# The last four steps of a gated linear-attention kernel: two PSUM banks for attention, scores behind attention, and the last tile finished on VectorE

## What was changed

Within the last four steps, attention of steps 4 and 6 goes to bank `pG` and that of steps 5 and 7 stays in `pY`, so each waits for the `gated` of two steps before. TensorE makes the scores of the next step right behind attention, then the state, the sum of squares and, last, the output of the step before. ScalarE, VectorE and GpSimd have new orders for steps 5 to 7. After step 7 VectorE makes the last remainder `yl`, the last tile has `acc * g + x` prepared in `acc` ahead of the last output, and the output is finished from PSUM by one multiplication and one addition on VectorE.

```diff
+        def y_bank(s, last):
+            return pG if last and s >= CU and s % 2 == 0 else pY
```

In the list of TensorE:

```diff
+                    if last and s >= CU:
+                        if s == CU:
+                            scores(t, s, u)
+                        attention(t, s, K + s, u, y_bank(s, last),
+                                  (v_gc, after(T + 2 * CU - 1)) if s == CU else (v_yg, after(t - 2)))
+                        if s < CH - 1:
+                            scores(t + 1, s + 1, u)
+                        if s < KEPT:
+                            chunk_state(K + s, s, u)
+                        sum_squares(t)
+                        output(t - 1, None)
+                        continue
```

In the list of ScalarE:

```diff
+                    if last and s > CU:
+                        scores_hi(t)
+                        rms(t - 1)
+                        if nxt:
+                            exp_cum(t + 1, s + 1, T)
+                        if s < KEPT:
+                            weighted_hi(K + s)
+                        if nxt:
+                            next_decay(t + 1, s + 1, G)
+                        y_hi(t - 1)
+                        y_square(t, y_bank(s, last))
+                        continue
```

In the list of VectorE:

```diff
+            def squares_lo(t):
+                dve.wait_ge(a_y2, after(t)); dve.wait_ge(a_y2h, after(t))
+                minus(sl[:, :], pZ[:, :], sh[:, :]).then_inc(v_y2l, 1)
+
+            def prepared_tile(j, c):
+
+                k = j * CH + c
+                a = acc[:, c * 512:(c + 1) * 512]
+                dve.wait_ge(v_acc, after(ALL_STEPS - CH - 1)); dve.wait_ge(fin_in[k % 2], (k // 2 + 1) * 32)
+                tt(a, a, fg[k % 2][:, :], ALU.mult).then_inc(fin_p, 1)
+                dve.wait_ge(fin_p, 1)
+                tt(a, a, fx[k % 2][:, :], ALU.add).then_inc(fin_p, 1)
+
+            def last_tile(j, c):
+
+                k = j * CH + c
+                q = fg[k % 2][:, :]
+                dve.wait_ge(pe_o, after(ALL_STEPS - 1)); dve.wait_ge(fin_p, 2)
+                tt(q, pO[:, :], q, ALU.mult).then_inc(fin_p, 1)
+                dve.wait_ge(fin_p, 3)
+                tt(q, q, acc[:, c * 512:(c + 1) * 512], ALU.add).then_inc(fin_a, 1)
...
+                    if last and s > CU:
+                        decayed_scores(t, s)
+                        scores_lo(t)
+                        state(K + s - 1, s - 1)
+                        if s < KEPT:
+                            weighted_values(K + s, s, U + s // CU)
+                        gated(t - 1, y_bank(s - 1, last))
+                        if s < KEPT:
+                            weighted_lo(K + s)
+                        product(j, s - 2)
+                        squares_lo(t)
+                        if s < CH - 1:
+                            accumulate(t - 1, s - 1, False)
+                        continue
...
                 if last:
-                    gated(T + CH - 1)
+                    prepared_tile(j, CH - 1)
+                    gated(T + CH - 1, y_bank(CH - 1, last))
+                    dve.wait_ge(a_yh, after(T + CH - 1))
+                    minus(yl[:, :], yw[:, :], yh[:, :]).then_inc(g_yl, 1)
+                    accumulate(T + CH - 2, CH - 2, False)
+                    product(j, CH - 2)
...
-            product(BATCH - 1, CH - 2)
-            accumulate(ALL_STEPS - 1, CH - 1, False)
-            product(BATCH - 1, CH - 1)
+            dve.wait_ge(fin_a, after(TILES - 2))
+            last_tile(BATCH - 1, CH - 1)
```

In the list of GpSimd:

```diff
+                    if last and s > CU and nxt:
+                        mask(t + 1, s + 1, T)
                     if not (first and s == 0):
                         y_lo(t - 1)
...
-                    if nxt:
+                    if nxt and not (last and s > CU):
                         mask(t + 1, s + 1, T)
...
                 if last:
                     gated_rms(T + CH - 1, CH - 1)
-                    y_lo(T + CH - 1)
+                    finish(j, CH - 2)
...
-            finish(BATCH - 1, CH - 2)
-            finish(BATCH - 1, CH - 1)
```

More of the change, by code:

```diff
@@ L253, in build @@
             sem("gl_" + n) for n in ("ax", "ax_hi", "ax_lo", "pe", "z", "clamp", "exp", "ln", "sigm", "gated")]
-        fin_m, fin_a = sem("fin_mul"), sem("fin_add")
+        fin_m, fin_a, fin_p = sem("fin_mul"), sem("fin_add"), sem("fin_last")
         block = ctx.enter_context(nc.Block())
@@ L549, in values_transpose, with attention @@
                 last.then_inc(pe_vt, 1)
-            def attention(t, s, k, u):
+            def attention(t, s, k, u, pY, free):
                 pe.wait_ge(a_dh, after(t)); pe.wait_ge(v_dl, after(t))
@@ L554, in attention @@
                     pe.wait_ge(a_v, after(u)); pe.wait_ge(v_vl, after(u))
-                pe.wait_ge(v_yg, after(t - 1))
+                pe.wait_ge(*free)
                 intra = mm3(pY[:, :], chunk(vh, s), chunk(vl, s), dech[:, :], decl[:, :], True, s == 0)
@@ L620, in steps @@
                         scores(t, s, u)
-                    attention(t, s, K + s, u)
+                    attention(t, s, K + s, u, pY, (v_yg, after(t - 1)))
                     if ahead:
@@ L813, in scores_hi, with y_square @@
                 f(dech[:, :], pS[:, :], ACT.Copy).then_inc(a_dh, 1)
-            def y_square(t):
+            def y_square(t, pY):
                 act.wait_ge(pe_y, after(t))
@@ L913, in steps @@
                             w_hi(G, N, m, k)
-                    y_square(t)
+                    y_square(t, y_bank(s, last))
                     if nxt:
@@ L1132, in state, with gated @@
                 last.then_inc(v_st, 1)
-            def gated(t):
+            def gated(t, pY):
                 dve.wait_ge(g_t, after(t))
@@ L1184, in steps @@
                     if not (first and s == 0):
-                        gated(t - 1)
+                        gated(t - 1, pY)
                     scores_lo(t)
@@ L1201, in steps @@
                             nc.vector.memset(acc[:, (CH - 1) * 512:CH * 512], 0.0)
-                    dve.wait_ge(a_y2, after(t)); dve.wait_ge(a_y2h, after(t))
-                    minus(sl[:, :], pZ[:, :], sh[:, :]).then_inc(v_y2l, 1)
+                    squares_lo(t)
                     if look:
```

## What the kernel has to compute

```python
G = jnp.cumsum(gc, axis=-1)
scores = jnp.einsum('bhnid,bhnjd->bhnij', qc, kc)
decay = jnp.where(causal, jnp.exp(G[..., :, None] - G[..., None, :]), 0.0)
y_intra = jnp.einsum('bhnij,bhnjd->bhnid', scores * decay, xc)
...
y_inter = jnp.einsum('bhnid,bhnde->bhnie', qc * jnp.exp(G)[..., None], prev)
y = (y_intra + y_inter)
rms = jnp.sqrt(jnp.mean(jnp.square(y), axis=-1, keepdims=True) + RMS_EPS)
y = y / rms * gnorm_w
y = y * (gate * jax.nn.sigmoid(gate))
s = y.reshape(B, L, H * D) @ Wo.T
...
x = x + s * g
```

## Where the time went without the edit

| what | value |
|---|---|
| median of three runs | 1870.38 us |
| the profiled execution's own time, and its span | 1869.88 us, 1868.0 us |
| busy over the span: PE, DVE, ACT, POOL | 97%, 69%, 66%, 71% |
| TensorE busy of 1800 to 1812 us (with projections), granted clock | 12.00 of 12.00 us, 1.00 |
| TensorE busy of 1818 to 1829 us, granted clock | 8.20 of 11.00 us, 0.99 |
| TensorE busy of 1829 to 1838.5 us, granted clock | 6.70 of 9.50 us, 0.83 |
| TensorE busy of 1838.5 to 1849 us, granted clock | 7.70 of 10.50 us, 0.99 |
| TensorE busy of 1849 to 1868 us, granted clock | 8.20 of 19.00 us, 0.77 |

### One profiled run, no edit

One profiled execution on the slowest core, in us unless ns is written; L12 is line 12 of the kernel. 1 busy time (PEld: TensorE's weight loads), 2 busy tenths in 40 slices (PEclk: granted clock), 3 DMA queues, 4 the chain that ended last, 5 costly groups with the idle time before them and its releaser, 6 DMA issues. The chain is left out here.

```text
span 1868.0 us, 29193 instructions
## 1 busy us (share of the span) xinstructions
PE 1812.8 (97%) x8264; PEld 1449.7 (78%) x8264; DVE 1296.1 (69%) x2515; ACT 1236.7 (66%) x2396; POOL 1322.8 (71%) x1072
## 2 busy tenths in 40 slices
PE   5998999999999999999999999999999999999995
PEld 4776888878787878888787788878888887878774
DVE  5575677767766776767677767776667676766674
ACT  4565766677666767676666666766676767666663
POOL 2345767777776767777788877777776777767674
PEclk9999999999999999999999999999999999999998
DMA  7322212121111112121343211121121212111112
GB/s 232 113 91 69 62 46 63 43 71 39 62 56 51 59 48 63 33 79 39 131 141 101 79 57 57 41 66 52 51 67 40 67 30 82 39 62 56 51 62 85
DMA packets 69596, 127.69 MB, mean 68 GB/s; under 512 B 7504, under 2 KB 8096, under 8 KB 69536
## 3 DMA queue, kind: packets, MB, share of 16 engines
q1 hardware_dynamic: 68880, 125.33, 21.2%
q0 software_dynamic: 656, 1.64, 0.3%
HBM read 114.10 MB, written 12.85 MB: 68 GB/s over the span
## 5 line engine op out<-in xcount | busy, mean ns | idle before, releaser
L482 PE MATMUL pO<-wh,yq 128*128 128x512 f32 (+1 forms) x1032 | 347.7, 397 | 5.6 <-POOL yq L1418 5.6
L1418 POOL TENSOR_TENSOR yq<-yw,yq 128x512 fp32r<-128x512 f32 x128 | 208.9, 1632 | 152.0 <-ACT yq L780 147.8
L1413 POOL TENSOR_TENSOR yw<-yw,s 128x512 f32<-128x512 f32 x128 | 164.9, 1288 | 187.2 <-ACT yw L780 187.1
L1428 POOL TENSOR_TENSOR wl<-raw,wh 128x512 fp32r<-128x512 f32 x214 | 272.9, 1299 | 0.0
L1071 DVE SCALAR_TENSOR_TENSOR pS<-pS,scal,dec 128x128 f32<-128x128 f32 x512 | 144.9, 352 | 166.9 <-PE pS L482 135.5
L482 PE MATMUL pQ<-xh,wh 128*128 128x512 f32 x512 | 249.9, 488 | 0.0
L482 PEld LDWEIGHTS pO<-wh,yq 128*128 128x128 f32 (+1 forms) x1032 | 194.9, 189 | 52.0 <-issue 6.0
L482 PE MATMUL pG<-xh,wh 128*128 128x512 f32 x512 | 212.2, 415 | 0.0
L482 PE MATMUL pO<-wl,yq 128*128 128x512 f32 x512 | 203.1, 397 | 0.0
L482 PE MATMUL pG<-xh,wl 128*128 128x512 f32 x512 | 202.5, 396 | 0.0
L482 PE MATMUL pG<-xl,wh 128*128 128x512 f32 x512 | 200.8, 392 | 0.0
(11 more groups left out here) (201 smaller groups left out, 4458.4 us busy)
## 6 DMA issues: line engine op xcount, KB each, us to landing
raw<-wstream SPq DMA_DIRECT2D x224, 256.0 KB, 2.9
gb<-decay_rows SPq DMA_DIRECT2D x128, 256.0 KB, 3.2
acc<-x SPq DMA_DIRECT2D x16, 256.0 KB, 8.4
fg<-gate_layer SPq DMA_DIRECT2D x16, 256.0 KB, 3.3
fx<-x SPq DMA_DIRECT2D x16, 256.0 KB, 3.4
out<-fg SPq DMA_DIRECT2D x16, 256.0 KB, 2.1
x_hi<-xh SPq DMA_DIRECT2D x2, 1024.0 KB, 4.9
x_lo<-xl SPq DMA_DIRECT2D x2, 1024.0 KB, 7.4
```

The source lines that it names most:

```text
L482: return nc.tensor.matmul(o, l, r, start=start, stop=stop)
L1413: tt(heads(yw[:, :]), heads(yw[:, :]), chunk_of(s_v, s), ALU.mult).then_inc(g_t, 1)
L1418: tt(yl[:, :], yw[:, :], yh[:, :].bitcast(F32), ALU.subtract).then_inc(g_yl, 1)
L1428: tt(slab(wl, k), part(raw, slot), slab(wh, k).bitcast(F32), ALU.subtract).then_inc(w_lo_done, 1)
```

## A guess before measuring

A chain across four engines was taken to set the pace in the last four steps: 5.6 (two steps) + 1.1 (step 4) - 1.0 (tail) = 5.7 us slower, low clock perhaps adding 1 to 3; 1876.0 us, range 1871.0 to 1880.5.

## Timing with the edit

New time over old: 1.0052, so slower.

The changed kernel takes 1879.05 us (median of five runs, 1878.38 to 1880.61) against 1869.81 us for the kernel before in the same comparison: ratio 1.0052, 95% interval 1.0041 to 1.0063. It is 9.2 us slower.

What follows compares the result with a forecast made beforehand.

Steps and rivals of the forecast that it cites:

- the tail: From `decayed_scores(7)` to the last addition's end: 20.6 us instead of 21.6 with the last output at low clock, 18.3 at high clock.
- This part of the prediction: Steps 5 to 7: VectorE keeps `accumulate(t-1)` ahead of `decayed_scores(t+1)`, so early scores go unused; two steps cost 26.0 instead of 20.4.
- The step: One new step, counted from the end of `sum_squares`, through output, accumulation, scores, root, mask, decay and squares: about 13.0 us.
- the way into step 5: Step 4 passes on `decayed_scores(5)` about 1.1 us later, because it now waits for output 3 and its accumulation.
- the mask and the decay, ahead of the squares: ScalarE's order makes root, mask (0.63 us) and decay (1.27) stand before `y_square`, where before only attention did.
- The sum of squares: TensorE puts `output(t-1)` behind `sum_squares(t)`, so `sum_squares` (0.46 us) joins the loop.
- the root of step 7: In the tail: step 7's root no longer stands behind an output of 3 us, named as a gain.
- The remainder's move to VectorE: In the tail: the last remainder moves from GpSimd (1.26 us) to VectorE (0.69).
- the one exchange that the prediction names: In the tail: the last GpSimd addition of 1.26 us becomes one of 0.69.
- The last output: End of the kernel: at low clock as before, 5.46 us; if it runs fast, the kernel is 3.4 slower instead of 5.7.
- low-clock stretches: TensorE idles more; stretches such as 3 us of attention where 1.7 is usual may add 1 to 3 us.
- The case against: Attention overlapping the previous tile's normalisation hides decay and mask: steps 8.5 us, time 1864; faster by over 0.2% got 0.09.

## Looking back

### Why the prediction was right in its direction and wrong about the tail

**Main cause.** The change makes scores early and gives attention a second bank, but VectorE, which works in the order of its list, still adds the previous output before it takes the next scores, and TensorE now makes that output last in the step. So the output (3.0 us) and its accumulation stand in one chain with everything up to the next squares. With VectorE's accumulation put one step later, and nothing else, the kernel went from 1879.05 to 1868.14 us and the step from 13.3 to 9.0 us. This part of the prediction was right and was shown.

**The step.** Forecast 13.0 us, from lengths of the kernel before put into the new order; measured 13.30 and 13.31. The two steps lost 6.2 us instead of 5.6, the way into step 5 lost 1.16 instead of 1.1. That the mask and the decay, ahead of the squares, belong to the chain was right as well: with the decay behind the squares one step took 12.3 us, another 12.8, though the kernel's 1878.65 us alone would not show it. The prediction says that before the change only attention stood ahead of the squares. In ScalarE's list the root and `y_hi` did too; new is that the decay stands there, and that root and mask come so late that it has to wait for them. GpSimd's mask took 1.09 instead of 0.63 us, but beside it ran a second chain of nearly the same length, which the prediction left out: state, weighted values and their high part on VectorE and ScalarE; both reach the decay within 0.1 us of each other (high part started at 1828.59, decay at 1829.08, mask's end at 1829.04).

**The sum of squares.** The prediction said that TensorE's new order puts it in the loop. With output ahead of it, one step took 12.4 us, another 13.8 with a slow output, and the kernel 1879.76 us. So this order is a small part, about 1 us a step, and the accumulation the large one.

**The step that failed.** The prediction said that the tail, from `decayed_scores(7)` to the end of the last addition, gains 1.0 us: it priced the shorter remainder and finish, and took the preparation of the last tile as free. The tail lost 2.53. VectorE prepares the tile ahead of the last `gated`, and the `x` that this needs had not been loaded: that load follows the store of the tile two before from the same buffer. The product that `gated` needs was ready at 1861.82 us, the load let VectorE go on at 1864.12, the preparation took 1.3, and `gated` started at 1865.45. With the preparation moved beside the last output the kernel took 1875.69 us instead of 1879.05; on top of the later accumulation it brought 1864.66 instead of 1868.14. The tail itself came down from 24.2 to 21.4 us: 2.8 of the 3.6 us came back, since `y_hi` then waited for output 6.

**Luck in the tail.** Taking the 3.6 us of this wait from the 24.2 of the tail leaves 20.6, which is the number forecast for it, but its parts are others. The prediction has a gain because the root of step 7 no longer stands behind an output. The root came later instead: 8.85 us after `decayed_scores(7)` against 7.86 before, because `y_hi` of step 6, which waited 2.17 us for `gated`, now stands ahead of the squares of step 7. With the new tail but the old order of steps it was 7.85 us. The remainder's move to VectorE brought nothing here, since accumulation 6 now stands between it and the last output: from the end of `y_hi` to the output it is 1.47 us against 1.44 before. The finish from PSUM brought 1.34 us (1.41 instead of 2.75), more than the 0.57 of the one exchange that the prediction names. The last output took 4.69 us at a granted clock of 0.63 against 5.46 at 0.52, where the forecast had 5.46 again. These parts (1.0 lost, 1.3 and 0.8 gained) come to the 1.0 us of the forecast by chance.

**The clock.** One to three microseconds were set aside for low-clock stretches, outside the sum. They occurred (the last eight products of attention 5 took 1.96 us instead of 1.05, scores 6 took 1.90 instead of 1.02, and the granted clock from attention 5 to 1833 us was 0.75), but behind them ScalarE was not free yet, so they cost nothing there. The likeliest value, 1876.0, was 3 us short: the tail missed by 3.5 us, the steps and the way into step 5 by 0.65, and the profiled execution had come to step 4 1.05 us earlier than that of the kernel before, ahead of all that the change affects.

**The case against.** The prediction named steps of 8.5 us and 1864 us as the other way out, because attention would hide the decay and the mask. The numbers nearly came once the accumulation had moved (steps of 9.0 us) and the tail was mended as well (1864.66 us), but not for that reason: in those steps mask, decay, `y_hi` and squares still follow one another, and the next decayed scores wait for the last of them. A gain was there, behind two places in VectorE's list. What the decay costs in those shorter steps no run shows.

The Trainium skill, "Perfetto Trace Analysis", section Matmuls, advises that independent matmul groups rotate through PSUM banks, so that reading one overlaps the next. The traces agree that this is possible: with the accumulation later, attention 5 started at 1824.48 us in one bank, and `gated(4)` read the other at 1826.31. But the kernel that had the second bank and the accumulation in its old place lost 9.2 us. No run has the second bank alone.

### What to carry to other kernels

When work is made available earlier on one engine, walk down the list of the engine that takes it: an operation ahead of it that waits for something late cancels the gain, and can put the late thing into the loop. Before an operation that "only prepares" is set ahead of one on the critical path, look up when its inputs land; here the load of a tile came only after the store two tiles before, from the same buffer. Price a reordering by going once around the loop with the measured lengths, the tail included with its loads. And when a total comes out as forecast, compare its parts: once the wait for the load is taken out of this tail, the misses in its other parts cancel.

### What the runs showed of the hardware

- VectorE and GpSimd slowed each other where both operands of VectorE came from SBUF. The weighted values took 0.69 us before and 1.29 in the changed kernel, from 1840.57, while GpSimd's product ran from 1840.03 to 1841.30; the mask behind it took 1.09 instead of 0.63. With the last tile prepared beside the last output, VectorE's addition of `x` took 1.66 instead of 0.69 us, and the GpSimd addition beside it 1.66 instead of 1.28. The Trainium skill, "SBUF — State Buffer", section "Who interferes with whom", says that a `tensor_tensor` with both inputs in SBUF contends with GpSimd's reads; the traces agree with these lengths.
- The same idle time did not give the same clock. Before the first product of attention 4, TensorE was idle for 3.29 us in the changed kernel and in the one with the last tile prepared beside the last output. The product took 0.76 us in the first and 0.47 in the second, and from it to the next scores it was 3.0 us at a granted clock of 0.52 (1814.26 to 1817.28) and 1.7 at 1.00 (1813.33 to 1814.99). Low-clock stretches that fell in different places are also what blurred two experiments: with the decay behind the squares the last output took 5.43 us instead of 4.69, and with the output ahead of the sum of squares one output took 4.48 us and the next 3.08.
